# Late blocks of the second aggregation: built over 56 steps in bunches of four visits, by way of memory, instead of one step each

## The chip, the cores and the metric

The kernel runs on one core of a Trainium2 chip. The metric is the device time of one execution in microseconds (us), median of several runs. The engines are PE (TensorE, matrix products; PEld is its weight load), DVE (VectorE), ACT (ScalarE), POOL (GpSimd, which issues the gathers) and SP (SyncE, which issues most plain DMAs). A letter q behind a name is the engine's queue of issues.

## The reference: two graph networks over one edge list

12500 nodes with 128 features, 400000 edges (`src`, `dst`) sorted by `dst`. `dst` is drawn as the square of a uniform number, so low nodes have many edges and high nodes few. Three times the rows of a table are gathered by `src` and summed by `dst`:

```
h = relu(layernorm(x));  x = x + leaky(segment_sum(norm * (h[src] + h[src]*h[dst] @ W1.T + b1), dst))
h = relu(layernorm(x))
h1 = relu(h @ Ws0.T + segment_sum(h[src], dst) / max(deg, 1) @ Wn0.T + c0)
x = x + h1 @ Ws1.T + segment_sum(h1[src], dst) / max(deg, 1) @ Wn1.T + c1
```

The second and third sums (`nth` 1 and 2 in the kernel) run over the same edges as the first (`nth` 0).

## The kernel before

Nodes are cut into 98 tiles of 128 (`tiles`). A sum over edges is made in one of two ways for each tile of destinations. For a dense tile, a block of counts (98 tiles of sources x 128 destinations, fp8, 1568 KB) says how often each source feeds each destination, and the sum is 98 products of 128x128 counts with the table's tiles (`product`, L1692); one such row of 98 products is a step. The other tiles are tails: their edges' rows are gathered by POOL with indirect DMAs (`gather`, L1460) into a ring of slots of up to five chunks, and one subgroup of up to five products (`subgroup`, L1597) adds a slot.

The first sum has 50 dense steps, the second and third have 64 (`STEPS`). The 50 blocks are built during the first sum and stored in `counts`. The 14 further ("late") blocks, groups 50 to 63, are built during the second sum. A block of theirs takes 64 visits (`visit`, L1656): one visit multiplies two one-hot matrices made of 128 edges (a 128x128 of the sources' low parts and a 128x196 of keys) and gives the counts of two destinations in a PSUM bank. DVE makes the one-hots for four visits together (`one_hots`, L1984 and L1989, twice each), into one of three buffers. Two visits fill a unit, and ACT evicts a unit from one of two banks to fp8 (`evict`, L1245).

In the kernel before, `built_in[1]` maps steps 8, 12, ..., 60 of the second sum to these blocks; the block for step s is built in step s-1, its visits one by one between products 12 and 78 (`built_at`), and evicted straight into the stage buffer (two of them, `stage`) that step s reads. For step s there is then no load; after its eviction SP stores the block to `counts` for the third sum, and the next load into that stage buffer waits for the store. All other steps load their block two steps ahead (`load_c`, L1056).

Each step's block is cast from fp8 to fp32r in 14 pieces of seven tiles (`cast_piece`), into a ring of four pieces (`PIECES`): a cast waits until the product row four pieces earlier is done, and PE waits for the cast. Pieces 1, 3 and 5 of every seven are cast by DVE (L2169 in the second sum; L2171 in the third, where it is a sum with zeros from PSUM), the others by ACT (L1361). ACT and DVE run their work in an order written out by the piece: `hots_at`, `evicts_at`, `keys_at`, `take_at`, `ready_at` and others name the piece behind whose cast something stands.

The edges' records for late blocks come in batches of two blocks: POOL lands them (L1446), PE turns them into banks 4 and 6 (`turn_records`, L1564 and L1565), DVE makes keys and ACT lows from these. Late visits use banks 4 and 5. A step takes its finished sums on DVE (`take`), and small products per tile follow for the next table (L1622, L1632).

Of the kernel before, what the change touches and what calls it, by code (L numbers as in the profile page):

```python
# [18 lines left out]
P = 128  # L19
CHUNKS = 5  # L20
# [5 lines left out]
HALF = 7  # L26
# [12 lines left out]
RING = (5, 4, 4)  # L39
# [14 lines left out]
LATE_BANKS = (4, 5)  # L54
FIRST_DUE = 150
# [85 lines left out]
def program(nc, x, src, dst, W1, b1, Ws0, Wn0, c0, Ws1, Wn1, c1, out, n_nodes):  # L141
# [63 lines left out]
    built_in = [{}, dict(zip(range(8, 8 + 4 * (STEPS[1] - STEPS[0]), 4), range(STEPS[0], STEPS[1]))), {}]  # L205
# [20 lines left out]
    loads_to, stores_to, so_far = {}, {}, [[0, 0], [GROUPS // 2, GROUPS // 2]]  # L226
    for nth in range(1, 3):
        for s in range(2, STEPS[nth]):
            k = (s + stage_turn[nth]) % 2
            if s in built_in[nth]:  # L230
                so_far[1][k] += nth == 1
                stores_to[built_in[nth][s]] = so_far[1][k]
            else:
                so_far[0][k] += 1
                loads_to[nth, s] = so_far[0][k]
# [9 lines left out]
    counts = nc.dram_tensor("counts", [STEPS[1], loops, P, 2 * HALF * P], F8).ap()  # L245
# [7 lines left out]
    with ExitStack() as ctx:  # L253
# [13 lines left out]
        A_S = A_RING + max(RING[0] * CHUNKS * W0 // 2, RING[1] * CHUNKS * PAIR)  # L267
# [18 lines left out]
        ring_r = placed("ring_r", A_RING, (RING[1] * CHUNKS, PAIR))  # L286
# [32 lines left out]
        stage = [view(k * C_COLS, tiles, P, dt=F8) for k in range(2)]  # L319
        Xp = view(A_X, tiles, W0, dt=BF16)  # L320
# [297 lines left out]
        turned_by = [{}, dict(zip((2, 4) + tuple(range(13, 8 * (batches_to[1] - batches_to[0]) - 3, 8)), range(batches_to[0], batches_to[1]))), {}]  # L618
        turn_at = [{tiles * s + 44: k for s, k in turned_by[nth].items()} for nth in range(3)]
# [17 lines left out]

        def built_at(w, g):

            return 12 + (w - starts_at[g]) * 66 // visits_in[g]  # L640
# [38 lines left out]
        for s, g in built_in[1].items():  # L679
            for f in range(hot_at(starts_at[g]), hot_at(starts_at[g + 1])):  # L680
                hots_at.setdefault(piece_of[1, s - 1, built_at(hots_to[f] - hots[f][2] * hots[f][4], g) // HALF] + 1, []).append(f)
            for q in units_of[g]:
                evicts_at.setdefault(piece_of[1, s - 1, min(built_at(visits_to[q] - 1, g) // HALF + 2, halves - 1)], []).append(q)
        for s, k in turned_by[1].items():
            keys_at[piece_of[1, s, 8]] = k
# [1552 lines left out]
```

## Time and profile before

| | us |
|---|---|
| median of 3 runs (lowest, highest) | 4672.99 (4663.13, 4683.35) |
| the profiled execution | 4650.36 |
| its span, first to last instruction | 4648.6 |
| mean granted TensorE clock, share of full | 0.938 |
| PE busy | 3624.5 (78%) |
| DVE busy | 2750.5 (59%) |
| POOL busy | 2509.2 (54%) |
| ACT busy | 2187.1 (47%) |

The first sum and its preparation end at about 2321 us; the second sum runs to about 3583 us, the third from there to the end. Times within the profile are counted from the span's start. A step's borders are the starts of every 98th product of L1692 in these two sums. The first two steps of each sum are mixed with what goes before, and the stretch from step 4 to step 59 of the second sum is 2410.8 to 3522.6 us.

### The profile page before, as it was taken

The page shows a single profiled execution, that of the slowest core. Times are in us where ns is not written, and L with a number is a line of the kernel's source. Part 1 is how long each engine was busy: PE and PEld are TensorE (multiplying, and loading weights), DVE is VectorE, ACT ScalarE, POOL GpSimd, SP SyncE. Part 2 cuts the span into 40 slices and gives each one's busy share as a digit, 9 for nine tenths or more (in the row PEclk, how much of TensorE's full clock was granted, in tenths as well). Part 3 has the DMA queues.
Part 4 walks back from the last instruction along what each step waited for, and adds up shares of the span by engine and source line. Part 5 has one row for each costly group of instructions (what it writes and reads, how often), then busy time and mean ns, then how long its engine had stood idle before and what let it go on. Part 6 is the DMA issues. An engine that isn't in the chain of part 4 may idle for free.

```text
span 4648.6 us, 73931 instructions
## 1 busy us (share of the span) xinstructions
PE 3624.5 (78%) x26412; PEld 2912.0 (63%) x26412; DVE 2750.5 (59%) x7631; ACT 2187.1 (47%) x4235; POOL 2509.2 (54%) x2533
## 2 busy tenths in 40 slices
PE   0067777777788777878878888888898788888887
PEld 0044444455555545545577877878788787888887
DVE  4587766665666555666535555565655455565555
ACT  1322444444444444444445656565656344444444
POOL 7314555555554555555355555655554556666664
PEclk9998888898988999999989999999999999999999
DMA  6252333333343444443655555546466666666664
GB/s 168 54 136 73 91 108 114 114 115 112 113 120 110 116 119 118 121 122 116 192 188 161 189 162 168 181 141 204 145 208 224 212 198 192 210 211 204 209 205 156
DMA packets 501925, 708.73 MB, mean 152 GB/s; under 512 B 66926, under 2 KB 440019, under 8 KB 501051
## 3 DMA queue, kind: packets, MB, share of 16 engines
q1 hardware_dynamic: 327426, 384.17, 25.4%
q0 software_dynamic: 116048, 284.86, 21.4%
q10 hardware_dynamic: 58080, 34.88, 2.5%
q8 instruction: 217, 3.56, 0.3%
q14 instruction: 154, 1.26, 0.1%
HBM read 530.06 MB, written 174.54 MB: 152 GB/s over the span
## 4 chain that ended last, share of the span: by engine, by line
PE 67%; issue 9%; DVE 9%; another core or an unknown queue 7%; ACT 6%; DMA 1%; POOL 1%; ACTq 0%; DVEq 0%; POOLq 0%; SPq 0%
PE ps L1692 47%; PE ps L1656 10%; PE ps L1597 6%; ACT cast_r L1361 3%; ACT arena L1245 3%; DVE arena L1989 2%; PE ps L1632 2%; DVE arena L1984 2%; DVE cast_r L2171 1%; PE ps L1610 1%; PE ps L1622 0%; DMA Xr<-parts 0%; DVE arena L1829 0%; DVE arena L1823 0%
## 5 line engine op out<-in xcount | busy, mean ns | idle before, releaser
L1692 PE MATMUL ps<-Xr,cast_r 128*128 128x256 f32 (+1 forms) x12544 | 1847.3, 297 | 243.4 <-ACT cast_r L1361 91.1
L1460 POOL DMA_INDIRECT ring_r<-parts,arena x1322 | 1322.5, 1000 | 1008.5 <-PE ps L1597 358.9
L1692 PEld LDWEIGHTS ps<-Xr,cast_r 128*128 128x128 f32 x12544 | 1673.4, 196 | 307.9 <-issue 136.9
L1245 ACT ACTIVATE arena<-ps 128x392 fp8e3<-128x392 f32 x2048 | 982.9, 499 | 1238.7 <-PE ps L1656 872.1
L1656 PE MATMUL ps<-arena 128*128 128x196 bf16 (+1 forms) x5550 | 1200.6, 249 | 456.9 <-issue 249.3
L1460 POOL DMA_INDIRECT arena<-parts,arena x984 | 1011.5, 1028 | 831.8 <-PE ps L1597 540.5
L1361 ACT ACTIVATE cast_r<-arena 128x896 fp32r<-128x896 fp8e3 x1024 | 946.7, 947 | 953.0 <-PE ps L1692 765.7
L1692 PE MATMUL ps<-arena 128*128 128x388 bf16 x4900 | 1234.1, 347 | 39.5 <-DVEq L2064 20.7
L1656 PEld LDWEIGHTS ps<-arena 128*128 128x128 bf16 x5550 | 539.4, 104 | 805.2 <-issue 368.7
L1984 DVE TENSOR_TENSOR arena<-arena 128x384 bf16<-128x384 bf16 (+4 forms) x1618 | 564.9, 381 | 650.3 <-PE ps L1656 471.4
L1989 DVE TENSOR_TENSOR arena<-arena 128x588 bf16<-128x588 bf16 (+4 forms) x1618 | 656.8, 438 | 0.0
L2171 DVE TENSOR_TENSOR cast_r<-arena,ps 128x896 fp32r<-128x896 fp8e3 x384 | 414.0, 1084 | 407.7 <-PE ps L1692 296.8
L1692 PEld LDWEIGHTS ps<-arena 128*128 128x128 fp8e3 x4900 | 484.7, 102 | 257.1 <-issue 49.2
L2169 DVE CAST cast_r<-arena 128x896 fp32r<-128x896 fp8e3 x384 | 247.0, 645 | 490.4 <-PE ps L1692 341.2
L1597 PE MATMUL ps<-arena 128*128 128x388 bf16 x984 | 212.6, 347 | 0.0
L1597 PE MATMUL ps<-ring_r,S_r 128*128 128x256 f32 x1322 | 211.6, 289 | 0.0
L1597 PEld LDWEIGHTS ps<-ring_r,S_r 128*128 128x128 f32 x1322 | 183.2, 195 | 0.3
L1632 PE MATMUL ps<-w_t,arena 128*128 128x256 f32 x392 | 130.6, 418 | 8.3 <-issue 6.7
L1597 PEld LDWEIGHTS ps<-arena 128*128 128x128 bf16 x984 | 96.8, 103 | 62.8 <-issue 17.2
L1534 PE MATMUL ps<-arena 128*128 128x21 f32 (+1 forms) x8 | 2.5, 395 | 169.6 <-DVE arena L1824 126.4
L1446 POOL DMA_INDIRECT arena<-records,first_edge x40 | 50.9, 1273 | 138.2 <-PE ps L1565 123.5
L2007 DVE TENSOR_TENSOR S_r<-arena 128x256 fp32r<-128x256 bf16 (+1 forms) x288 | 119.8, 457 | 9.6 <-remote 6.0
(191 smaller groups left out, 1918.8 us busy)
## 6 DMA issues: line engine op xcount, KB each, us to landing
arena<-counts SPq DMA_DIRECT2D x110, 1568.0 KB
counts<-arena SPq DMA_DIRECT2D x64, 1568.0 KB
Xr<-parts SPq DMA_DIRECT2D x28, 896.0 KB, 11.8
ring_r<-parts,arena POOLq DMA_INDIRECT x1322
arena<-table SPq DMA_DIRECT2D x294, 64.0 KB
arena<-parts,arena POOLq DMA_INDIRECT x984
parts<-arena ACTq DMA_DIRECT2D x110, 128.0 KB
parts<-arena SPq DMA_DIRECT2D x86, 128.0 KB
```

Source lines behind the costliest of these rows:

```text
L1245: act.activation(stage[k][:, :, a - g * P:b - g * P], ps[:, unit_bank(q), 0:(b - a) * tiles].rearrange("p (n a) -> p a n", n=b - a), ACT.C ...
L1361: act.activation(to, of, ACT.Copy).then_inc(s_castA, 1)
L1460: pool.indirect_dma_start(to, None, parts_of[nth], bass.IndirectOffsetOnAxis(ap=tail_idx[:, i, first + c:first + c + 1], axis=0)).then_inc ...
L1597: t = pe.matmul(bank(b, 0, w), hots_of, rows_of, start=first + c == 0, stop=first + c == tail_visits[tail_order[nth][i]] - 1, skip_group_c ...
L1632: pe.matmul(bank(7, 0, 2 * P), hT[:, r % 2, :], w_t[:, 2 * nth + 1:2 * nth + 3, :].rearrange("p k f -> p (k f)"), start=True, stop=True).t ...
L1656: pe.matmul(bank(unit_bank(q), c_0, c_0 + width), hot_of_go(f)[:, c * P:(c + 1) * P], hot_of_go(f)[:, key_at:key_at + width], start=j == 0 ...
L1692: m = pe.matmul(bank(b, 0, w), counts_of, rows_of, start=e == 0, stop=e == tiles - 1, skip_group_check=True)
L1984: dve.tensor_tensor(hot_of_go(f)[:, lo * P:hi * P].rearrange("p (v f e) -> p v f e", v=v, e=2), low_of(k)[:, at_c, :].unsqueeze(2).to_broa ...
L1989: d = dve.tensor_tensor(hot_of_go(f)[:, visits * P + lo * width:visits * P + hi * width].rearrange("p (v f e) -> p v f e", v=v, e=2), key_ ...
L2007: d = dve.tensor_tensor(to[:, e + lo:e + hi, :].rearrange("p c (f e) -> p c f e", e=2), tail_rel[:, i, first + lo:first + hi, :].unsqueeze ...
L2169: dve.tensor_copy(to, of).then_inc(s_castV, 1)
L2171: dve.tensor_tensor(to, of, none_p.unsqueeze(2).to_broadcast([P, HALF, P]), ALU.add).then_inc(s_castV, 1)
```

## The change

The late blocks are built from step 4 to step 59 without a break: in each step 16 visits, in bunches of four behind products 10, 34, 58 and 82. Four steps make a block. A unit is evicted into one of two small buffers that hold 16 destinations (`run`, a run is 98 x 16 bytes per partition), SP stores each full run to a new tensor `counts_late`, and a late block is loaded from there like the others, two steps ahead, for the steps 10, 14, ..., 62. Its casts read it run by run (16 bytes of each). The run buffers lie where the gather ring of the second sum had its fourth slot; that ring has three slots there, and four again in the third sum, whose gathers wait for the last stores. Records are turned behind product 94 instead of 44, in steps 2 and 3 (before 2 and 4), then in 13, 21, ... as before; keys and lows are made one step later in the order, at its third piece. ACT's evictions stand four pieces behind their bunch, and wait for the store of the run before the last.

```diff
-RING = (5, 4, 4)
+RING = (5, 3, 4)
+LATE_FROM = 4
+LATE_SPOTS = (10, 34, 58, 82)
+LATE_TURN = 94
+LATE_RUN = 16
+LATE_RUNS = P // LATE_RUN
+LATE_BUFS = 2
...
+    def spot_of(w):
+        v = w - starts_at[GROUPS]
+        return LATE_FROM + v // per_step, LATE_SPOTS[v % per_step // LATE_AT_ONCE]
+    late_from = LATE_FROM + steps_each + 2
+    built_in = [{}, dict(zip(range(late_from, late_from + steps_each * (STEPS[1] - GROUPS), steps_each), range(GROUPS, STEPS[1]))), {}]
...
-        turned_by = [{}, dict(zip((2, 4) + tuple(range(13, ...
-        turn_at = [{tiles * s + 44: k for s, k in turned_by[nth].items()} for nth in range(3)]
+        turned_by = [{}, dict(zip((2, 3) + tuple(range(13, ...
+        turn_at = [{tiles * s + LATE_TURN: k for s, k in turned_by[nth].items()} for nth in range(3)]
...
+        for f in range(hots_in[0], len(hots)):
+            s, e = spot_of(hots_to[f] - hots[f][2] * hots[f][4])
+            hots_at.setdefault(piece_of[1, s, e // HALF] + 1, []).append(f)
+        for q in range(len(units)):
+            if run_of[q] >= 0:
+                s, e = spot_of(visits_to[q] - 1)
+                evicts_at.setdefault(piece_of[1, s, e // HALF] + 4, []).append(q)
         for s, k in turned_by[1].items():
-            keys_at[piece_of[1, s, 8]] = k
+            keys_at[piece_of[1, s + 1, 3]] = k
...
             if c < 2:
-                if nth == 1 and s in built_in[1]:
-                    eng.wait_ge(s_evict, evicts_of[built_in[1][s]])
-                elif s >= 2:
+                if s >= 2:
                     eng.wait_ge(s_c[stage_of(nth, s)], 16 * loads_to[nth, s])
...
+            to = cast_r[:, g % PIECES * HALF:(g % PIECES + 1) * HALF, :]
+            if dense_at[nth][s] < GROUPS:
+                return to, stage[stage_of(nth, s)][:, a:a + HALF, :]
+            return to.rearrange("p t (r n) -> p t r n", n=LATE_RUN), stage_late[stage_of(nth, s)][:, :, a:a + HALF, :].rearrange("p r t n -> p t r n")
...
                 casts_of_step(sp, nth, s - 2)
-                if s - 2 in built_in[nth] and nth == 1:
-                    sp.wait_ge(s_counts[k], 16 * stores_to[built_in[nth][s - 2]])
...
+                if g < GROUPS:
+                    sp.dma_start(in_runs(k), counts[g].rearrange("c p e -> p c e")).then_inc(s_c[k], 16)
+                else:
+                    for b in range(LATE_BUFS):
+                        sp.wait_ge(s_counts[b], stored_runs(b, (g - GROUPS + 1) * LATE_RUNS))
+                    sp.dma_start(stage_late[k].rearrange("p r t n -> p r (t n)"), counts_late[g - GROUPS].rearrange("r p e -> p r e")).then_inc(s_c[k], 16)
+            def store_run(n):
+                sp.wait_ge(s_evict, evicts_to[last_of_run[n]])
+                sp.dma_start(counts_late[n // LATE_RUNS, n % LATE_RUNS], run[n % LATE_BUFS].rearrange("p t n -> p (t n)")).then_inc(s_counts[n % LATE_BUFS], 16)
...
-                        if s + 2 < STEPS[nth] and s + 2 not in built_in[nth]:
+                        if nth == 1:
+                            for n in (2 * (s - LATE_FROM) - 1, 2 * (s - LATE_FROM)):
+                                if 0 <= n < late_stores:
+                                    store_run(n)
+                        if s + 2 < STEPS[nth]:
                             load_c(nth, s + 2)
-                        if s + 1 in built_in[nth] and nth == 1:
-                            g, k = built_in[nth][s + 1], stage_of(nth, s + 1)
-                            sp.wait_ge(s_evict, evicts_of[g])
-                            sp.dma_start(counts[g].rearrange("c p e -> p c e"), in_runs(k)).then_inc(s_counts[k], 16)
...
                     for q in evicts_at.get(g, []):
-                        if q == units_of[unit_groups[q][0]][0]:
-                            casts_of_step(act, nth, s - 1)
-                        evict(q, stage_of(nth, s + 1))
+                        n = run_of[q]
+                        if n == 0:
+                            act.wait_ge(s_tail, subs_before[1])
+                        elif n >= LATE_BUFS:
+                            act.wait_ge(s_counts[n % LATE_BUFS], stored_runs(n % LATE_BUFS, n))
+                        evict(q, None)
...
-                    pool.wait_ge(s_tail, max(m - RING[1] + 1, subs_before[1]))
+                    pool.wait_ge(s_tail, max(m - RING[nth] + 1, subs_before[nth]))
...
                         product(nth, s, e)
-                        if s + 1 in built_in[nth]:
-                            g = built_in[nth][s + 1]
-                            if e == 12:
-                                pe.wait_ge(s_key, units[units_of[g][0]][0] + 1)
+                        for w in late_at.get((s, e), []) if nth == 1 else []:
+                            if w == late_at[s, e][0]:
+                                pe.wait_ge(s_key, records_out[0])
                                 pe.wait_ge(s_w1free, tiles)
-                            for w in range(starts_at[g], starts_at[g + 1]):
-                                if built_at(w, g) == e:
-                                    visit(w)
+                            visit(w)
```

## Rows read from the trace of the kernel before

**Rows 1.** The head of the page

```profile
span 4648.6 us, 73931 instructions
```

**Rows 2.** Busy time by stretch: steps 4 to 59, and the third sum's last 62

```profile
core 0: us, PE busy (x) PEld busy (x) DVE busy (x) ACT busy (x) POOL busy (x), PEclk, DMA share, GB/s
...
2410.80:3522.60 1111.80, 971.50 (x7246) 883.75 (x7245) 630.22 (x1859) 683.18 (x1244) 633.89 (x598) 0.96 0.53 171
...
3633.60:4648.60 1015.00, 864.09 (x6730) 826.44 (x6729) 591.54 (x948) 453.24 (x495) 606.10 (x641) 0.98 0.63 199
```

**Rows 3.** The same view of the 14 steps that build: first, and sum with mean

```profile
2462.80:2491.80 29.00, 24.75 (x177) 20.04 (x176) 22.35 (x80) 22.11 (x45) 11.06 (x12) 0.94 0.23 64
...
sum 424.30, PE 351.53 PEld 282.04 DVE 316.91 ACT 315.59 POOL 188.74; mean PE 25.11 PEld 20.15 DVE 22.64 ACT 22.54 POOL 13.48
```

**Rows 4.** Its sums over the 14 steps one, two and three behind a build

```profile
sum 207.90, PE 200.84 PEld 197.74 DVE 97.00 ACT 122.79 POOL 135.83; mean PE 14.35 PEld 14.12 DVE 6.93 ACT 8.77 POOL 9.70
...
sum 243.40, PE 209.76 PEld 201.93 DVE 107.48 ACT 122.73 POOL 153.30; mean PE 14.98 PEld 14.42 DVE 7.68 ACT 8.77 POOL 10.95
...
sum 236.20, PE 209.37 PEld 202.03 DVE 108.82 ACT 122.07 POOL 156.03; mean PE 14.95 PEld 14.43 DVE 7.77 ACT 8.72 POOL 11.14
```

**Rows 5.** Waits of that stretch: who waited for whom, total us, times, longest

```profile
DVE cast_r L2169 <- PE ps L1692: 295.0, 163, 5.7
...
PE ps L1656 <- ACT arena L1245: 44.7, 60, 4.1
...
PE ps L1692 <- ACT cast_r L1361: 36.6, 26, 3.5
...
PE ps L1656 <- DVE arena L1989: 4.3, 7, 1.5
```

**Rows 6.** Groups by line and shape in that stretch: busy us, mean ns, idle before

```profile
L1460 POOL DMA_INDIRECT ring_r<-parts,arena x595 | 631.0, 1060 | 475.2 <-PE ps L1597 267.9 <-issue 159.9 <-remote 47.4
L1361 ACT ACTIVATE cast_r<-arena 128x896 fp32r<-128x896 fp8e3 x449 | 419.3, 948 | 311.0 <-PE ps L1692 246.7 <-remote 52.5 <-issue 11.2
...
L2169 DVE CAST cast_r<-arena 128x896 fp32r<-128x896 fp8e3 x337 | 216.9, 645 | 413.6 <-PE ps L1692 295.5 <-remote 89.8 <-issue 23.7
L1245 ACT ACTIVATE arena<-ps 128x392 fp8e3<-128x392 f32 x448 | 214.2, 497 | 101.4 <-PE ps L1656 71.5 <-remote 20.3 <-issue 1.4
...
L1989 DVE TENSOR_TENSOR arena<-arena 128x392 bf16<-128x392 bf16 x448 | 140.5, 354 | 0.0
L1984 DVE TENSOR_TENSOR arena<-arena 128x256 bf16<-128x256 bf16 x448 | 109.7, 286 | 39.9 <-PE ps L1656 34.0 <-remote 3.1
```

**Rows 7.** The same view of the third sum's steps 2 to 62

```profile
L1460 POOL DMA_INDIRECT ring_r<-parts,arena x640 | 606.3, 947 | 375.1 <-issue 163.9 <-remote 147.7 <-PE ps L1597 63.6
...
L2171 DVE TENSOR_TENSOR cast_r<-arena,ps 128x896 fp32r<-128x896 fp8e3 x366 | 394.5, 1084 | 375.6 <-PE ps L1692 284.1 <-remote 80.4 <-issue 10.2
```

**Rows 8.** Timeline of PE (start, length): building step, first sum, plain step

```profile
2625.15 0.26 PE L1656 MATMUL ps<-arena 128*128 128x196 bf16 x1 [0.58 <-ACT arena L1245]
...
2625.39 0.26 PE L1656 MATMUL ps<-arena 128*128 128x196 bf16 x1
...
2139.19 0.25 PE L1656 MATMUL ps<-arena 128*128 128x196 bf16 x1
...
2141.20 0.42 PE L1656 MATMUL ps<-arena 128*128 128x196 bf16 x3
...
2835.08 4.20 PE L1692 MATMUL ps<-Xr,cast_r 128*128 128x256 f32 x34
```

**Rows 9.** Timeline at the start of the second sum, idle time and releaser in brackets

```profile
2361.28 0.95 ACT L1361 ACTIVATE cast_r<-arena 128x896 fp32r<-128x896 fp8e3 x1 [11.79 <-remote]
...
2366.24 0.95 POOL L1460 DMA_INDIRECT ring_r<-parts,arena  x1 [0.30 <-issue]
2371.13 0.63 DVE L2169 CAST cast_r<-arena 128x896 fp32r<-128x896 fp8e3 x1 [20.50 <-remote]
```

**Rows 10.** DMA issues of the page: count and KB each

```profile
arena<-counts SPq DMA_DIRECT2D x110, 1568.0 KB
```

## What I expect of the change

> **What bounds the kernel now.** The page's head gives the span, 4648.6 us [rows 1]. All edits lie in the second aggregation, so I went on to the busy time by stretch. Steps 4 to 59 of its 64 run from 2410.8 to 3522.6 us: 1111.8 us, 19.85 us a step. The third aggregation, same products and gathers but no blocks to build, takes 1015.0 us for its last 62 steps, 16.4 us each [rows 2]. The same view cut at each step (every 98th product) splits the 56 steps into four classes. The 14 steps that build a block sum to 424.3 us, 30.3 each [rows 3]. The 14 right behind them sum to 207.9 us (14.85 each), the next 14 to 243.4 and the last 14 to 236.2, together 17.13 us a step [rows 4]. So 38% of the stretch goes into a quarter of its steps.
>
> Why a build step is long: it holds 64 visits, 32 evictions and 16 one-hot bunches. In one of 29.0 us PE is busy 24.75, DVE 22.35, ACT 22.11 [rows 3]; in the plain steps DVE and ACT are busy 7 to 9 us [rows 4]. In the waits PE stands 44.7 us ahead of visits for L1245, the eviction that frees a PSUM bank, and 36.6 us ahead of products for ACT's cast [rows 5]. ACT does both in order, and so each feeds the other's delay. Plain steps stall too: DVE's casts wait 295.0 us for PE [rows 5], which in turn waits for casts.
>
> **The change, part by part.** *Visits on PE.* Now a visit and the product behind it start 0.24 us apart from the next such pair, and 34 products in a row take 4.20 us, 0.12 each; a lone visit so costs 0.12 us. Back to back, as seen in the first aggregation, three take 0.42 us and one 0.25, so each further one adds 0.085 [rows 8]. A bunch of four: 0.12 + 3 x 0.085 = 0.375 us, against 4 x 0.12 = 0.48. A step gets four bunches, 1.5 us; over the 896 visits bunching alone is 224 x 0.105 = 24 us, which the following sum holds already.
>
> *A step after the change.* I take a plain step that does not profit from the pause behind a build, 17.13 us [rows 4], and add the bunches: 18.6 us. 56 of them make 1043 us, **68 us less** than 1111.8. This assumes that the work of DVE and ACT hides. A bunch of one-hots is 2 x 286 + 2 x 354 ns = 1.28 us, four a step 5.1 us; eight evictions of 497 ns are 4.0 us [rows 6]. Spread, each step carries the stretch's means: DVE 630.2/56 = 11.3 us and ACT 683.2/56 = 12.2 us [rows 2] of 18.6, 61% and 66%. They fit, but in order between casts of 645 and 948 ns [rows 6] that PE needs at most three pieces (of seven products) after they may start. If that cover fails, the price is the first rival's.
>
> *Placing of the evictions.* They stand four pieces after their visits, mostly in pieces that DVE casts, so ACT's own casts wait up to 1.0 us (two evictions). PE no longer waits on them: the next bunch is 24 products, about 3 us, away and has both banks. New on ACT is a wait for the store of the run two earlier; queued behind it are ACT's casts, and PE behind these. That store was issued about a step earlier, so I cost it at nothing; a store later than that would hold ACT for its whole lateness.
>
> *SP's queue.* Each step gains two stores of 196 KB (1568 bytes on 128 partitions), waiting for evictions of this step; behind them stand the tile loads and the load of a count block two steps ahead, which waits for that step's last casts anyway, later than both evictions. So nothing. The 14 late steps gain a load of 1568 KB [rows 10]: 22 MB over 1043 us, 21 GB/s on top of 171 [rows 2], and 182 with the stretch 7% shorter, about 203; the third aggregation loads a block in every step beside its gathers at 199 GB/s [rows 2], so no load is late for bandwidth. If one is, a step's first cast and the whole step slip.
>
> *Casts out of the run layout.* A late block lies in runs of 16 nodes, so its casts read 16 bytes at a time. This trace has no such cast. Bounds on DVE: 645 ns as now, or the 1084 ns of its third-aggregation form [rows 6, 7]: 84 casts by 0.44 us, 0 to 37 us, of which a DVE at 61% hides most. Nothing excludes a small gain either, say 3 us, if a freer port lets gathers go at 947 ns as there [rows 7]. I take 8, near the hidden end. For ACT I leave the 948 ns [rows 6]; a tenth more would be 112 casts by 0.1 us, 11 us on an engine at 66%. What the Trainium skill says here (VectorE: DVE Perf Modes, section on Mode 2x_2P): a one-source copy runs two elements a cycle only if the outermost non-unit dimensions of source and destination are both even or equal; seven tiles outside on both sides keep it, a destination merged to 896 against seven loses it. By the first the sum is 8 us better, by the second up to 29 us worse.
>
> *Ring of three.* A gather may start when the third subgroup before is done. At 10.6 gathers a step (598 less 4 landings of records, over 56 [rows 2]), five a subgroup, that is 3 x 8.8 = 26 us ahead, against five gathers of 1.06 plus 0.30 us [rows 6, 9] and a landing; free in the steady state. At the start of the aggregation the ring's four slots are filled in one series that ends at 2367.2 us, and around it ACT stands 11.79 us and DVE 20.50 us before their casts [rows 9]. Five gathers less may shorten that by 0 to 6 us; I take 3. If the stand is not of the burst, nothing.
>
> *Turning records.* Five of seven turns fall into the building stretch, now at product 94 behind the last bunch's evictions (product 82), and keys are made at the next step's third piece while its first bunch waits at product 10. Each can stall PE by a cast and two evictions, 1.9 us [rows 6], and keys of some 0.7 us (an estimate, two operations of about the one-hots' length): 0 to 13 us together, I take 5. POOL's landing of records waits for turns as before, with gathers queued behind it; a fourth of a step remains there. The end wait of SP and POOL for the last stores comes three steps after the last run, so nothing.
>
> Sum: -68 + 8 - 3 + 5 = **-58 us**. The profiled execution took 4650.4 us (span 4648.6 [rows 1]); it lies 0.5% under the median of 4673.0, so the forecast goes on the median: 4673 - 58 = **4615 us**, 1.2% faster.
>
> **Rivals.** *Bunches that wait for their one-hots (slower).* One-hots of a bunch come one piece later in DVE's order than the bunch in PE's, behind a cast that itself waits for PE three pieces back: cast 0.65 and one-hots 1.28 us have to fit into three pieces, some 3.5 us, and a take or a gather's one-hots stand there too. For it: DVE's 295.0 us of waits for PE's products include one of 5.7 us [rows 5], so it starts late at times. Against: PE waits only 4.3 us for L1989 in today's build steps [rows 5], though at a slower pace. The gain is gone at 58/224 = 0.26 us a bunch; at 0.5 us the kernel takes 4673 - 58 + 112 = **4727 us**.
>
> *Stalls that stay (no change).* What a step loses may hang on the number of products, gathers and visits, not on their crowding. Then only bunching counts: 4673 - 24 = **4650**, between 4640 and 4675. For it: the third aggregation has nothing to build and still takes 16.4 us a step [rows 2].
>
> *More (faster still).* If the mean of all 42 plain steps, 687.5/42 = 16.4 us [rows 4], is the base, a step is 17.9 and the gain 110 us: **4563**. For it: steps behind a build run at PE's pace with 14.85 us [rows 4]. Against: these follow a pause, in which casts get ahead.
>
> *Slow casts on the path.* All 37 us of the longer DVE casts show: 4615 + 29 = **4644**. What would do it is the longer of the two forms in [rows 6, 7] in place of the shorter. The Trainium skill's page named above (VectorE: DVE Perf Modes, Mode 2x_2P) gives this where the dimensions differ.
>
> **How the numbers follow.** Forecast (4585 to 4643) 0.42; more 0.20; stalls that stay 0.20; slow casts 0.07; waiting bunches 0.11. About 0.5%, 23 us, can be told from no change here. Faster by that: 0.42 + 0.20 + part of slow casts = 0.66; within: 0.23; slower: 0.11. The range leaves out the better third of "more" and nearly all of "waiting bunches": 4545 to 4685.
>
> **What would show it.** Right: no step of 28 us or more, the 56 steps near 18.6 us each, no PE wait worth naming for L1245's successor, visits in groups of four. The first rival shows as PE idle ahead of visits for DVE's one-hots; the second as the same summed wait for casts as now plus that of the build steps; slow casts as a second DVE form near 1084 ns. Wrong would be a wait of ACT for the run stores, of the casts for a block's load, or POOL late with the three-slot ring.

## The result, and the profile after

The changed kernel takes **4539.9 us** (median of 9, 4512.4 to 4555.8) against 4673.4 for the kernel before on the same chip: ratio 0.9711 [0.9683, 0.9739], 133 us or 2.9% faster. The forecast was 4615, 58 us faster, in a range that ended at 4545: the direction was right and the gain more than twice as large.

The page's head, answering to [rows 1]:

```profile
span 4534.5 us, 74727 instructions
```

The busy time by stretch (steps 4 to 59 of the second sum, and the last 62 of the third; columns as in [rows 2]):

```profile
2419.80:3403.10 983.30, 894.17 (x7244) 856.44 (x7243) 656.08 (x1855) 661.70 (x1246) 611.49 (x599) 0.99 0.67 218
...
3517.00:4534.50 1017.50, 875.40 (x6731) 837.18 (x6729) 591.81 (x948) 453.54 (x495) 606.02 (x641) 0.96 0.62 198
```

The 56 steps fell from 1111.8 us [rows 2] to 983.3, so 17.56 us a step, not the forecast 18.6. Of the 128.5 us, PE was busy 77.3 less (971.5 to 894.2) and idle 51.2 less (140.3 to 89.1). Beside that, steps 0 to 3 took 11.6 us less (78.1 for 89.7), what lies ahead of them 20.5 us more though no edit touches it, and the rest of the kernel 5 us more; the spans so differ by 114.1. The mean granted clock, the third column from the right, rose from 0.96 to 0.99 of full.

The waits of that stretch, answering to [rows 5] (who waited for whom, total us, times, longest):

```profile
DVE cast_r L2211 <- PE ps L1736: 237.0, 151, 4.3
...
PEld ps L1700 <- issue: 85.6, 97, 2.5
...
PE ps L1700 <- DVE arena L2031: 30.3, 34, 2.4
...
PE ps L1736 <- ACT cast_r L1400: 6.0, 10, 2.2
```

The wait for the evictions that free a bank is gone (44.7 us in [rows 5]), and that for ACT's casts fell from 36.6 to 6.0. PE's wait ahead of visits for DVE's one-hots rose from 4.3 us [rows 5] to 30.3, and the row above it has 85.6 us in which the weight load of visits stood and the profile shows no releaser ("issue"). The groups by line and shape, answering to [rows 6], with PE's visits last:

```profile
L1400 ACT ACTIVATE cast_r<-arena 128x896 fp32r<-128x896 fp8e3 x449 | 420.8, 954 | 235.7 <-PE ps L1736 203.3 <-remote 22.9 <-issue 7.8
L2211 DVE CAST cast_r<-arena 128x896 fp32r<-128x896 fp8e3 x336 | 248.8, 742 | 304.7 <-PE ps L1736 237.0 <-remote 43.8 <-issue 22.7
L1284 ACT ACTIVATE arena<-ps 128x392 fp8e3<-128x392 f32 x448 | 201.1, 499 | 84.2 <-remote 51.7 <-PE ps L1700 25.5 <-issue 6.6
...
L1700 PE MATMUL ps<-arena 128*128 128x196 bf16 x896 | 113.6, 248 | 68.1 <-issue 36.2 <-DVE arena L2031 30.3 <-DVE arena L2004 0.3
```

Of PE's 89.1 us of idle time, 68.1 so lie ahead of visits. ACT's casts kept their length (948 to 954 ns). DVE's mean rose from 645 to 742: the late ones have a second form, as the same view of DVE around late step 10 (2522.6 to 2539.6 us) shows:

```profile
L2211 DVE CAST cast_r<-arena 128x896 fp32r<-128x896 fp8e3 x6 | 6.5, 1082 | 5.2 <-PE ps L1736 5.0 <-remote 0.2
```

Steps 14 to 16, a row each (columns as in [rows 2]):

```profile
2593.70:2613.41 19.71, 17.21 (x129) 16.47 (x128) 13.54 (x35) 11.74 (x24) 13.46 (x13) 0.91 0.59 189
2613.40:2628.83 15.43, 15.43 (x133) 15.15 (x132) 9.84 (x32) 11.22 (x21) 8.93 (x10) 1.00 0.68 226
2628.90:2648.21 19.31, 17.01 (x130) 16.40 (x129) 12.34 (x37) 12.93 (x26) 12.41 (x12) 0.91 0.65 214
```

Such rows hold what the class means of [rows 4] hid. These steps are either at full clock (1.00, all of it at 2.4 GHz) or have stood and run in part at the 1.2 GHz level (0.91). Of before's 28 plain steps two and three behind a build, 16 ran at full clock in 15.25 us with 1.00 us idle, and 12 below it in 19.64 us with 3.73 idle and 1.65 more busy. Their mean, 17.13, was my base. After the change 50 of the 56 steps run at full clock.

### The profile page after: what moved, and what is told of

It reads as the page before. It is cut to its first block, busy times and chain, and to the rows that moved or that the text cites. A ratio compares the mean times of both kernels' runs of the same rounds, so it can differ in the third digit from the quotient of the medians.

```text
span 4534.5 us, 74727 instructions
## 1 busy us (share of the span) xinstructions
PE 3557.6 (78%) x26412; PEld 2891.8 (64%) x26412; DVE 2779.2 (61%) x7631; ACT 2164.6 (48%) x4235; POOL 2495.3 (55%) x2533
## 4 chain that ended last, share of the span: by engine, by line
PE 67%; DVE 11%; issue 9%; another core or an unknown queue 8%; ACT 4%; DMA 1%; ACTq 0%; POOL 0%; DVEq 0%; SPq 0%; POOLq 0%
PE ps L1736 47%; PE ps L1700 10%; PE ps L1641 6%; DVE arena L2031 3%; DVE arena L2026 2%; ACT arena L1284 2%; PE ps L1676 2%; ACT cast_r L1400 2%; DVE cast_r L2213 1%; PE ps L1654 1%; PE ps L1666 0%; DVE cast_r L2211 0%; DVE arena L1871 0%; DVE S_r L2049 0%
## 5 line engine op out<-in xcount | busy, mean ns | idle before, releaser
L1736 PE MATMUL ps<-Xr,cast_r 128*128 128x256 f32 (+1 forms) x12544 | 1743.8, 292 | 174.5 <-issue 66.1
L1501 POOL DMA_INDIRECT ring_r<-parts,arena x1322 | 1299.2, 983 | 893.1 <-issue 331.3
L1736 PEld LDWEIGHTS ps<-Xr,cast_r 128*128 128x128 f32 x12544 | 1601.7, 194 | 230.1 <-issue 103.2
L1284 ACT ACTIVATE arena<-ps 128x392 fp8e3<-128x392 f32 x2048 | 969.0, 500 | 1246.1 <-PE ps L1700 824.2
L1501 POOL DMA_INDIRECT arena<-parts,arena x984 | 1024.2, 1041 | 843.9 <-PE ps L1641 548.0
L1700 PE MATMUL ps<-arena 128*128 128x196 bf16 (+1 forms) x5550 | 1084.1, 247 | 478.2 <-issue 236.3
L1700 PEld LDWEIGHTS ps<-arena 128*128 128x128 bf16 x5550 | 515.8, 104 | 784.8 <-issue 388.8
L2211 DVE CAST cast_r<-arena 128x896 fp32r<-128x896 fp8e3 x384 | 282.6, 737 | 369.1 <-PE ps L1736 288.6
L1641 PEld LDWEIGHTS ps<-arena 128*128 128x128 bf16 x984 | 97.6, 104 | 63.8 <-issue 19.1
L1476 POOL DMA_INDIRECT arena<-in_dst,arena x98 | 101.8, 1039 | 38.6 <-issue 29.9
```

The source lines that it names most:

```text
L1284: act.activation(to, ps[:, unit_bank(q), 0:(b - a) * tiles].rearrange("p (n a) -> p a n", n=b - a), ACT.Copy, saturate=False).then_inc(s_e ...
L1476: pool.indirect_dma_start(near[q % 7][:, t % HALF, :], None, dst.rearrange("(c e) -> c e", e=P), bass.IndirectOffsetOnAxis(ap=near_i[:, t: ...
L1501: pool.indirect_dma_start(to, None, parts_of[nth], bass.IndirectOffsetOnAxis(ap=tail_idx[:, i, first + c:first + c + 1], axis=0)).then_inc ...
L1641: t = pe.matmul(bank(b, 0, w), hots_of, rows_of, start=first + c == 0, stop=first + c == tail_visits[tail_order[nth][i]] - 1, skip_group_c ...
L1700: pe.matmul(bank(unit_bank(q), c_0, c_0 + width), hot_of_go(f)[:, c * P:(c + 1) * P], hot_of_go(f)[:, key_at:key_at + width], start=j == 0 ...
L1736: m = pe.matmul(bank(b, 0, w), counts_of, rows_of, start=e == 0, stop=e == tiles - 1, skip_group_check=True)
```

## The experiments

The runs came from chips of unequal speed (the kernel before took 4571 to 4577 us beside some, 4665 to 4673 beside others), so whole times are given as ratios to the kernel before beside them, in us only within one group. The table cuts the stretch of each profile at every 98th product: number, mean length and mean idle time of the steps at full clock (0.97 or more) and below, the length of the 56 steps, and the single stands of PE (idle times) of over 2 us in them. Idle time counts with the step of the instruction that ends it. Stretches of the same code differ by 1 to 11 us (after_no_build and bare_again, after and after_itself, fill_4x4 and fill_again, and the last two kernels of the third part), so no smaller difference between two single stretches is read.

| | at full clock: n, us, idle | below: n, us, idle | 56 steps | over 2 us |
|---|---|---|---|---|
| before | 36, 17.86, 1.46 | 20, 23.43, 4.39 | 1111.8 | 14 |
| before_ring3 | 33, 17.67, 1.51 | 23, 22.91, 3.64 | 1110.1 | 13 |
| before_thin | 54, 16.77, 0.69 | 2, 28.69, 3.43 | 962.8 | 0 |
| after | 50, 17.31, 1.50 | 6, 19.67, 2.31 | 983.3 | 5 |
| after_itself | 50, 17.27, 1.48 | 6, 20.67, 3.21 | 987.4 | 5 |
| after_no_build | 37, 15.46, 1.08 | 19, 19.48, 3.33 | 942.1 | 12 |
| bare_again | 36, 15.53, 1.28 | 20, 19.21, 3.04 | 943.3 | 14 |
| fill_4x4 | 50, 16.20, 0.58 | 6, 21.37, 3.28 | 938.1 | 3 |
| fill_again | 49, 16.51, 0.74 | 7, 19.73, 2.28 | 946.9 | 3 |
| fill_16x1 | 40, 16.28, 0.71 | 16, 20.23, 2.77 | 975.1 | 6 |
| fill_4x8 | 52, 16.93, 0.16 | 4, 21.13, 2.33 | 965.0 | 0 |
| bare_thin | 56, 13.82, 0.01 | none | 773.8 | 0 |
| fill_thin | 56, 15.32, 0.01 | none | 858.0 | 0 |
| after_single | 42, 18.75, 2.50 | 14, 21.39, 3.54 | 1087.0 | 16 |
| single_sooner | 44, 17.90, 1.61 | 12, 20.69, 2.80 | 1036.0 | 10 |
| after_hots_early | 50, 16.69, 0.82 | 6, 21.13, 3.52 | 961.3 | 3 |
| after_flat_view | 54, 16.80, 1.10 | 2, 21.27, 4.21 | 949.8 | 4 |
| after_runs_outer | 51, 17.06, 1.27 | 5, 19.67, 2.31 | 968.3 | 3 |
| after_both | 52, 16.79, 0.82 | 4, 17.89, 1.21 | 944.5 | 2 |

### Is it the ring, and what makes the stands?

before_ring3:

```diff
-RING = (5, 4, 4)
+RING = (5, 3, 4)
-                    pool.wait_ge(s_tail, max(m - RING[1] + 1, subs_before[1]))
+                    pool.wait_ge(s_tail, max(m - RING[nth] + 1, subs_before[nth]))
```

> The kernel before, with the gather ring of three slots in the second sum and nothing else changed. In the kernel before the 28 plain steps two and three behind a build took 17.13 us; 16 of them ran at full granted clock in 15.25 us, 12 at about 0.90 in 19.64. Theory R (ring): the four-slot ring lets POOL issue gathers in denser bursts, PE's signals then reach ACT and DVE late, PE stands and its clock drops; three slots should take these steps to 15.6 to 16.2 us and the kernel 40 to 60 us down, with at most 5 of the 28 below full clock. Theory F (filler): what removed the stalls in the changed kernel is the 16 visits a step, which keep PE busy while casts catch up; then three slots alone leave the plain steps at 16.8 to 17.4 us and the time within 15 us of the kernel before.

Ratio 1.0001 [0.9963, 1.0039]. Plain steps two and three behind a build took 16.70 us, 11 of 28 still below full clock: just under theory F's range, and not theory R's 15.6 to 16.2 with at most 5. The 56 steps are as long as before. The ring alone is worth nothing; theory R falls.

before_thin, and the same two lines in bare_thin and fill_thin further on (with `gathered_to` to match):

```diff
-                for c in range(count):
+                for c in range(0, count, 2 if nth == 1 and m - subs_before[1] >= RING[1] else 1):
```

> The kernel before with two or three of every four or five gathers of the second sum left out behind the ring's first pass (their products multiply rows that lie there from earlier, so the tails' sums are not those of the reference). Theory G (gathers make the stalls): the lag between PE's signal and the cast that waits for it was 0.4 us with three gathers or fewer issued in the 7 us before, 2.1 us with five, 4.9 with six; with some 6 gathers a step in place of 10.6 the lag falls to about 0.4 us, the plain steps to 14.2 to 14.6 us from 17.13, nearly all at full clock, and the kernel loses 42 x 2 = 80 to 110 us. Theory C (casts are simply too slow, or the products too fast): the idle time of a plain step stays near 2.2 us, the steps at 16.5 to 17.1 and the kernel within 25 us of before.

Ratio 0.9678 [0.9607, 0.9749]: 149 us less in the stretch, 106 in the 42 plain steps and 43 in the building ones. The 28 plain steps took 13.77 us, all at full clock, with 0.03 us idle. So the stands of plain steps come with the gathers, as theory G has it; theory C falls.

### What do the visits cost?

after_no_build, then bare_again (the same kernel):

```diff
-                        for w in late_at.get((s, e), []) if nth == 1 else []:
+                        for w in []:
-                    for f in hots_at.get(g, []):
+                    for f in []:
-                    for q in evicts_at.get(g, []):
+                    for q in []:
```

> The changed kernel without building: no one-hots, visits, evictions and run stores of late blocks, whose steps load another block's counts (all else as it is, so late blocks' sums are not the reference's). The changed kernel takes 17.56 us a step in steps 4 to 59. Price by the forecast: the four bunches are 1.5 us of PE's time and nothing else, so 16.0 us a step, 85 us less in all. Theory F (filler): the visits run while PE would stand for casts, so without them idle time rises from 1.59 to 2.1 to 2.3 us a step, steps below full clock return, and a step takes 16.6 to 17.2 us, 20 to 55 us less in all. Theory D (DVE and ACT, whose one-hots and evictions hold up casts, make what idle time is left): steps at 15.0 to 15.4 us, 120 to 145 us less.

Ratio 0.9616 [0.9543, 0.9688], 16.82 us a step, 19 of 56 steps below full clock again. The forecast's base of 17.13 was within 0.3 us of a step without building, and the building costs 41 us, where the forecast had 84. What is left out here is the one-hots, the visits, the evictions and the run stores. The turning of records and the casts in run form stay, and DVE's casts still average 746 ns, so their price is in the 16.82. Theory F's times fit, though idle time is 1.84 us a step and not its 2.1 to 2.3; theory D's don't.

fill_4x4 (and fill_again) adds to that PE's share of the building alone:

```diff
+                        if nth == 1 and LATE_FROM <= s < 60 and e in (10, 34, 58, 82):
...
+                            for _ in range(4):
+                                pe.matmul(bank(5, 0, 2 * tiles), iota_l, iota_k[:, 0:2 * tiles], start=True, stop=True, skip_group_check=True)
```

> The changed kernel without building (as in the run without one-hots, visits, evictions and run stores: 16.82 us a step in steps 4 to 59, 19 of 56 steps below full clock, 12 PE stands of over 2 us), to which PE gets four products of constants of a visit's shape behind products 10, 34, 58 and 82: PE's share of the building and nothing of DVE's or ACT's. Theory F (filler: products that wait for nothing take the place of stands for casts): 16.9 to 17.2 us a step, at most 8 steps below full clock, so that the 1.5 us of PE's time cost 0.1 to 0.4. Theory S (spreading the work of DVE and ACT, not PE's products, is what tamed the stands): the full price, 18.2 to 18.4 us a step, with as many low steps.

938.1 us with the products, 942.1 without, yet ratios of 0.9687 [0.9630, 0.9744] and 0.9616. Four kernels on one chip, with and without half of the gathers that make stands, tell more:

> The changed kernel without building, once more (no one-hots, visits, evictions and run stores; late blocks' steps load another block's counts), on one chip with the three beside it: 16.5 to 17.1 us a step in steps 4 to 59, 15 to 22 of 56 steps below full clock.

> The same with four products of constants behind products 10, 34, 58 and 82, 1.5 us of PE's time a step, 84 us in all if paid in full. Theory F with all of it hidden: within 15 us of the run without. Half hidden (as its whole time in the first run had it): 30 to 50 us more. Full price: 75 us or more.

> Without building, and with two or three of every four or five gathers of the second sum left out behind the ring's first pass (rows from earlier take their place, so the tails' sums are not the reference's). Theory G (gathers make the stands): 13.7 to 14.0 us a step, all at full clock, 150 to 175 us less than without building alone. If the stands are not of the gathers: 16 us or more a step.

> Half the gathers and the products of constants together. Theory F says that the products cost nothing because they take the place of stands; with no stands left there is nothing to take the place of, so here they cost 1.4 to 1.6 us a step, 75 to 90 us over the run beside it. If products of this kind are cheap whatever surrounds them: under 40 us.

| | gathers | median us | ratio |
|---|---|---|---|
| bare_again | all | 4498.8 | 0.9641 [0.9598, 0.9685] |
| fill_again | all | 4500.0 | 0.9641 [0.9602, 0.9680] |
| bare_thin | half | 4314.6 | 0.9227 [0.9187, 0.9267] |
| fill_thin | half | 4398.1 | 0.9396 [0.9355, 0.9437] |

The same 896 products cost **1 us** beside all gathers and **83 us** beside half of them, where no stands are left to fill. By the scatter of the six runs each, the first is good to some 20 us; the two pairs of stretches have -4 and +4. The full price, 84.2 us in the stretch, is 0.376 us a bunch: the forecast's 0.375. The four stretches, in the table's order, each as its kernel's view has it (columns as in [rows 2]):

```profile
2396.80:3340.10 943.30, 836.65 (x6348) 807.68 (x6348) 442.32 (x960) 485.52 (x796) 608.00 (x598) 0.95 0.63 203
```

```profile
2400.30:3347.20 946.90, 894.81 (x7245) 859.40 (x7243) 445.09 (x963) 485.04 (x794) 607.95 (x599) 0.99 0.63 203
```

```profile
2416.80:3190.60 773.80, 773.22 (x6348) 767.99 (x6348) 446.37 (x963) 491.51 (x796) 350.08 (x342) 1.00 0.62 204
```

```profile
2419.20:3277.20 858.00, 857.49 (x7244) 842.24 (x7243) 446.28 (x963) 493.07 (x796) 349.42 (x342) 1.00 0.57 184
```

Beside all gathers the products add 58.2 us of busy time, not 84, because the other products run less at the lower clock (0.95 to 0.99), and take 54.6 us off the idle time (106.7 to 52.1). The waits for casts in bare_again and then in fill_again show where that sits:

```profile
PEld ps L1736 <- issue: 58.7, 50, 4.4
PE ps L1736 <- ACT cast_r L1400: 47.6, 40, 3.2
...
PE ps L1736 <- DVE cast_r L2211: 15.0, 16, 2.3
```

```profile
PEld ps L1736 <- issue: 31.2, 37, 4.4
...
PE ps L1736 <- ACT cast_r L1400: 12.3, 19, 2.1
...
PE ps L1736 <- DVE cast_r L2216: 9.2, 13, 1.7
```

fill_16x1 puts all 16 behind product 10 (`e in (10,)`, `range(16)`):

> The same 16 products of constants, all behind product 10 of a step. If the filler works by its place (time for late casts has to be there where they are late): the stands in the other seven eighths of the step stay, 17.6 to 18.3 us a step and 10 or more steps below full clock. If only the longer step counts (fewer gathers in a unit of time): as with four times four, within 0.2 us a step.

17.41 us a step, 16 steps below full clock, 28 to 37 us more than in four places. By its place and number of low steps it behaves as the first theory says, at a lower price than it gave; the whole time (0.9644 [0.9586, 0.9701]) can't tell the two apart.

fill_4x8 doubles the products (`range(8)` at the four places):

> The changed kernel without building, with eight products of constants at each of the four places, 3 us of PE's time a step: 16.75 us a step with four at each place, of which 15.62 busy in steps at full clock. Theory F: the first 1.5 us took most of the stands (idle time 0.87 us a step is left), so the second costs 1.0 to 1.5 us a step, 55 to 85 us over the run with four. If the second is as free as the first: under 25 us.

965.0 us: the second 1.5 us cost 18 to 27 us, a fifth to a third of their price, and not the 55 to 85 expected. Stands of over 2 us are gone and 0.32 us of idle time a step is left. So still more products of PE than the kernel's visits could be had below price.

### What do DVE's and ACT's parts cost?

after_itself is the changed kernel once more, beside the last three of this part:

> The changed kernel as it is, on the chip of the runs beside it, for their comparison: a ratio of 0.968 to 0.974 to the kernel before, 17.4 to 17.7 us a step in steps 4 to 59, 4 to 8 steps below full clock.

It came out so: 0.9727 [0.9672, 0.9783], 17.63 us a step, 6 low steps. Against the fill runs (938.1 and 946.9) the rest of the building, one-hots, evictions and run stores, costs 36 to 49 us.

after_hots_early makes one-hots sooner:

```diff
-            hots_at.setdefault(piece_of[1, s, e // HALF] + 1, []).append(f)
+            hots_at.setdefault(piece_of[1, s, e // HALF] - 2, []).append(f)
```

> The changed kernel with each bunch's one-hots three pieces sooner in DVE's order (two pieces ahead of the bunch's own piece in place of one behind it). In the changed kernel PE stands 30.3 us ahead of visits for DVE's one-hots and its weight load 85.6 us for nothing that the profile shows. If these waits are on the path: 25 to 60 us less. If they only take the place of the wait for the next cast: within 12 us of the changed kernel. If one-hots ahead of a cast hold that cast up: 10 to 30 us more.

961.3 us in the stretch, 22 to 26 less; whole time 0.9684 [0.9608, 0.9760], which alone tells nothing from 0.9711. Idle time at full clock fell from 1.50 to 0.82 us a step, and PE's idle time ahead of visits from 68.1 to 13.7 us, most of the part without a releaser with it (36.2 to 8.8): that part too was a wait for one-hots. It was 54.4 us shorter and the stretch only 22 to 26, as PE's idle time ahead of its other work grew.

after_flat_view reads late blocks straight:

```diff
-            if dense_at[nth][s] < GROUPS:
+            if nth == 1 or dense_at[nth][s] < GROUPS:
```

> The changed kernel whose casts of late blocks read the stage buffer straight through, as they read the other blocks, though the block lies there in runs (so late blocks' columns are mixed up and their sums not the reference's). In the changed kernel DVE's 384 casts of the second sum average 737 ns against 645 before; if the 84 late ones carry it all, they take 1.07 us each. Straight reads should bring them to 645 ns. If their 0.42 us is on PE's path: 20 to 36 us less. If hidden: within 8 us of the changed kernel.

DVE's casts are back at 642 ns and the stretch at 949.8, 34 to 38 us less (0.9657 [0.9605, 0.9709]): on the path. after_runs_outer keeps the numbers right and changes the walk alone:

```diff
-            return to.rearrange("p t (r n) -> p t r n", n=LATE_RUN), stage_late[stage_of(nth, s)][:, :, a:a + HALF, :].rearrange("p r t n -> p t r n")
+            return to.rearrange("p t (r n) -> p r t n", n=LATE_RUN), stage_late[stage_of(nth, s)][:, :, a:a + HALF, :]
```

> The changed kernel whose casts of late blocks walk the same elements in another order: the eight runs outermost, then seven tiles, then 16 nodes, on both sides, in place of tiles, runs, nodes. The numbers computed are the same. With straight reads (columns mixed up) the stretch took 949.8 us in place of 983.3. Theory M (what makes the cast 1.07 us is the form of its walk, which is the rule for the outermost dimensions): DVE's late casts at about 0.65 us and the stretch 25 to 35 us shorter than the changed kernel's. Theory B (what makes it is reading 16 bytes at a time): late casts stay near 1.07 us, the time within 8 us.

DVE's casts by the same view of its stretch, and around its late step 10:

```profile
L2211 DVE CAST cast_r<-arena 128x896 fp32r<-128x896 fp8e3 x336 | 215.2, 641 | 321.8 <-PE ps L1736 239.8 <-remote 53.4 <-issue 27.6
```

```profile
L2211 DVE CAST cast_r<-arena 128x896 fp32r<-128x896 fp8e3 x6 | 3.7, 623 | 6.5 <-PE ps L1736 6.5
```

Late casts went from 1082 to 623 ns with the same 16-byte reads: theory M on the cast. The stretch lost 15 to 19 us, less than with straight reads at the same cast length. Single stretches of the same code differ by up to 11 us (938.1 and 946.9; 944.5 and 955.5 in the last two runs of this part), so the price is told as 15 to 38. Why straight reads gave more was not tried.

> Runs outermost and the one-hots three pieces sooner, together. If both act on PE's path by themselves (22 us for the one-hots in the stretch, 25 to 35 for the casts): 45 to 60 us less than the changed kernel, 16.6 to 16.8 us a step. If they shorten the same stands: 30 to 40 us less. If the walk changes nothing: as the one-hots alone, about 20 us less.

This kernel has both edits. 944.5 us, 39 to 43 less than the changed kernel, about the sum of the two alone, and as long as without building (942.1, 943.3), though those two kept the slow casts. PE's idle time ahead of visits is nearly gone:

```profile
L1700 PE MATMUL ps<-arena 128*128 128x196 bf16 x896 | 116.4, 251 | 4.5 <-issue 3.5 <-ACT arena L1284 0.9
```

Whole time 4512.6 against 4537.9 for after_itself on the same chip. To the kernel before that is 0.9657 [0.9611, 0.9703] against 0.9727: by medians the fastest kernel that computes everything and adds no idle products, though the two intervals overlap.

The last adds to it:

```diff
+                        if nth == 2 and 4 <= s < 62 and e in (10, 34, 58, 82):
...
+                            for _ in range(2):
+                                pe.matmul(bank(6, 0, 2 * tiles), iota_l, iota_k[:, 0:2 * tiles], start=True, stop=True, skip_group_check=True)
```

> The same, and in steps 4 to 61 of the third sum, which has no building, two products of constants behind products 10, 34, 58 and 82 that nobody reads (in the second sum, sixteen of them a step cost nothing at all: 938.1 us with them, 942.1 without). Theory F: eight of them, some 0.8 us of PE's time a step, bring the third sum's steps from 16.2 us to 15.6 to 16.0 and 10 to 35 us for the whole. If PE's stands there are only shifted: 0 to 15 us less; if their price is paid in full: 45 us more than without them.

No gain that shows: 4505.1 us, 0.9643 [0.9595, 0.9692]; steps 4 to 61 of the third sum took 16.34 us with the products and 16.27 without, with 1.66 for 2.17 us idle. Stands were filled, and no time came of it there. Its second sum, the same code as after_both's, took 955.5 us, so both edits together are worth 28 to 43 us.

### What is bunching worth?

```diff
-        return LATE_FROM + v // per_step, LATE_SPOTS[v % per_step // LATE_AT_ONCE]
+        return LATE_FROM + v // per_step, 10 + 5 * (v % per_step)
```

> The changed kernel with each of a step's 16 visits by itself, behind products 10, 15, 20 to 85, in place of four bunches of four; one-hots still by four. By the forecast's prices (0.12 us for a lone visit, 0.085 for each further one of a bunch) a step's visits take 1.92 us in place of 1.5: 24 us more over 56 steps. Theory F: spread filler catches more stands, so part of it or all comes back: 0 to 15 us more.

104 us more in the stretch (0.9960 [0.9922, 0.9997] to the kernel before). PE's busy time at full clock rose by 0.45 us a step, near the forecast's 0.42; most of the rest is a wait that bunches don't have:

```profile
PE ps L1700 <- ACT arena L1284: 67.5, 53, 6.8
```

single_sooner evicts earlier:

```diff
-                evicts_at.setdefault(piece_of[1, s, e // HALF] + 4, []).append(q)
+                evicts_at.setdefault(piece_of[1, s, e // HALF] + 2, []).append(q)
```

> Single visits behind products 10, 15 to 85, with evictions two pieces behind a unit's last visit in place of four. If the 104 us that single visits cost were the wait for banks: 17.6 to 18.2 us a step, the price of unbunched visits (0.45 us of PE's busy time a step) and no more than that over the changed kernel's 17.56. If evictions between ACT's casts are what costs, wherever they stand: 19 us or more a step.

18.50 us a step, between the two (0.9847 [0.9775, 0.9919] to the kernel before). PE's wait for banks is nearly gone (6.0 us), and in its place ACT, in order, stands for visits ahead of its casts:

```profile
ACT arena L1284 <- PE ps L1700: 290.1, 222, 4.4
```

So bunching four, evicted four pieces later, is worth 49 to 104 us as against single visits, not 24. The waits shown fit its giving two engines room to be out of step.

## Why the prediction was wrong, step by step

- **The mis-sized term: "I take a plain step ... and add the bunches."** The bunch was right, 0.376 us (forecast 0.375), and the base near: a step without building, but with slow casts and turns, is 16.83 us, where the forecast had 17.13 and 13 us for those two, 17.36. Adding them was the error: 84 us were counted in full, and nothing that shows (1 us, good to some 20) is what products of that length cost PE. The 17.13 held 2.17 us of idle time and the lower clock of 12 steps in 28, and products that wait for no cast go into just that time. The rows of single steps showed the two kinds ahead of the change; the class sums did not. I counted PE's time where the bound of a plain step was the casts' arrival.
- **"This assumes that the work of DVE and ACT hides."** Mostly wrong, in the other direction: beside the fill runs one-hots, evictions and stores cost 36 to 49 us, against nothing in the sum. Where the one-hots stand is 22 to 26 of it (after_hots_early).
- **Together:** 56 x (16.83 - 17.36) = -30, bunches 1 - 84 = -83, DVE's and ACT's part +43 (the middle of 36 to 49): -70 us. The forecast of the stretch, 1043 + 13 = 1056, becomes 986, and 983 to 987 was measured. This adds up by construction, as its terms are differences of the runs; why the base was 0.5 us a step too long stays open.
- **Casts out of the run layout: 8 us.** The bounds held (0 to 37), the pick near the hidden end did not: 15 to 38 in the changed kernel. How much of that lies in the 16.83 above, whose runs have the slow casts too, is not shown. The rival that all of it shows had its sign, a form of 1082 ns; its sum did not come, as the bunches cost so little. The rule cited from the Trainium skill (VectorE: DVE Perf Modes, section on Mode 2x_2P) agrees with the measured 1082 and 623 ns in its second reading: seven tiles outermost on one side lost the double rate, eight runs outermost on both sides, even and equal, kept it.
- **Ring of three: 3 us.** Nothing (before_ring3). The stand at the start of [rows 9] belonged to that one execution: steps 0 to 3 took 89.7 us in it and 71.9 to 81.0 in every later profile, that of before_thin, whose first pass fills four slots, among them.
- **Run stores and ACT: nothing.** Right. A run is four units, two bunches. Of the 84.2 us that ACT stood ahead of L1284, 33.6 lie ahead of the first unit of a run, the one that would stand for a store, and 39.8 ahead of the first unit of its second bunch, which has no store left to wait for.
- **Turns: 5 us.** About right in size: PE stood 4.3 us ahead of L1608 for evictions; what the keys cost is not shown.
- **Rivals.** "More" (17.9 us a step) came nearest, for a reason it didn't have. Bunches that wait for their one-hots do so: PE idles 68.1/224 = 0.30 us ahead of a bunch, more than the 0.26 at which the gain was to be gone. The gain stayed, and earlier one-hots, which took 54.4 us off that time, brought only 22 to 26, about 0.1 a bunch: about half of it came back as idle time ahead of other products. Stalls that stay with the number of gathers: refuted as a forecast, as idle time fell from 140.3 to 89.1 us, though gathers do make them.

## What to carry to other kernels

Work that waits for nothing, put in small bunches between work that stands for late partners, can cost less than its length, here nothing that shows where it fitted into the stands and the clock rose; its price is found by adding it alone, with and without the stands. So ahead of adding a term to a base, look whether the base's mean mixes undisturbed and disturbed parts, by a row for each, and ask which of its idle time the new work takes. And where a copy changes layout, try another order of the walk before the layout.

## What the runs showed of the hardware

- **Signals late beside gathers.** In the stretch of before I took the 424 casts that had stood, and measured the time from the start of the last product that frees their place to the cast's own start, against the gathers that POOL began from 6 us before that product to 1 us behind it. The means are 0.34 to 0.39 us with up to three gathers, 1.03 with four, 2.15 with five, 4.89 with six (in bare_again 0.42 to 0.53, 1.01, 2.34 and 5.68). Single lags scatter widely, from 0.3 to 7.6 us with five. In 110 of the 113 lags of over 2 us in before, the last update of the semaphore that the cast waits for lies within 0.15 us of the cast's start, so by the trace it is the signal that is late, and not the engine. Extra products don't cure this: fill_again has 1.25, 2.08 and 5.89 us, after 1.51 and 2.08 with four and five. They fill the time. It is not the load of the DMA engines: bare_thin had the same share (0.62 against 0.63) and a mean lag of 0.45 us or less whatever the count (109 casts with four gathers, 7 with five). So the lag seems to go with the lasting rate, 342 gathers in 773.8 us against 598 in 943.3. Why PE's signals are late then was not tried.
- **A stand costs more than itself.** In bare_again the steps below full clock were 3.7 us longer than the others, 1.8 of it idle time, the rest more busy time, at a mean granted clock of 0.89.
